# Five passes over the feed-forward weights, and a rearranged attention chain, in a transformer block on eight cores

### What is the reference?

```python
xc = x.reshape(N, Ls, 32, 64)
q, k, v = split(einsum('nlck,cki->nlci', xc, Wqkv) + bqkv)   # xc of layernorm(x)
scores = einsum('nlcd,nled->nldce', q, k) / 8
attn = softmax(scores, axis=-1)
ctx = einsum('nldcm,nlcd->nldm', attn, v).transpose(0, 1, 3, 2)
a = einsum('nlck,ko->nlco', ctx, Wout) + bout
x = x + layernorm(a)
y = silu(layernorm(x) @ w_gate.T) * (layernorm(x) @ w_up.T) @ w_down.T
x = x + layernorm(y)
```

### What was edited?

- The feed-forward work goes over the tokens in five windows of 3, 3, 3, 4 and 3 chunks, so matmuls, evictions and the final norm are 384 wide in four windows and 512 in one. Each window is a full pass over the weights, 480 pieces in place of 384.
- The first piece comes at operation 51. For 160 steps nine pieces come with every five operations, then two with each.
- For the first 51 operations TensorE adds all 32 blocks of the exponentials itself, and VectorE takes no part in the row sums. From there on VectorE does all of it, as before from operation 66.
- VectorE evicts q and v with one addition of the bias per 128x512 bank; ScalarE evicted them as eight 128x128 activations, and still does so for k.
- The norms behind a chunk's attention are in steps 1 to 3 of the next chunk (before: 1 to 6), the norm of the next input in steps 5 and 6 (before: 0 and 1). VectorE issues `scores` of the next operation ahead of the shifts, the residual and the normed values.
- 78 of the 96 copies are issued ahead of the first piece, the other 18 with it and the pieces behind it, one for each.

```diff
+WCH = (3, 3, 3, 4, 3)
+NW = len(WCH)
+C0 = [sum(WCH[:w]) for w in range(NW)]
-FFN0 = 70
-NSTEP = FFN0 + 64 * NW
+FFN0 = 51
-NZ = 66
+NZ = 51
+NCOPY = 96
+AHEAD = 78
+def first_piece(g):
+    s = max(g - FFN0, 0)
+    return min(9 * s // 5 if s < 160 else 288 + 2 * (s - 160), 96 * NW)
+NSTEP = FFN0 + 160 + (96 * NW - 288) // 2
+def direct(c):
+    return c < WCH[0] or c in (12, 15)
+def width(w):
+    return 128 * WCH[w]
...
         def row_total(n):
-            tensor.wait_ge(v_z, n + 1)
+            tensor.wait_ge(a_exp, n + 1)
...
-            z = zs_sb.ap().rearrange("p (j e t) -> p e j t", j=2, e=16)
-            for e in range(16):
+            z = es(n).rearrange("p (j e t) -> p e j t", j=2, e=32)
+            for e in range(32):
                 mm = tensor.matmul(out=fps[2 + n % 2].ap()[:, 0:128], lhsT=ident_sb.ap(),
-                                   rhs=z[:, e], start=(e == 0), stop=(e == 15))
+                                   rhs=z[:, e], start=(e == 0), stop=(e == 31))
...
                 for ft in range(NFT):
-                    mm = tensor.matmul(out=fps[fb + i].ap(),
+                    mm = tensor.matmul(out=fps[fb + i].ap()[:, 0:width(w)],
                                        lhsT=ring_sb[t % NR].ap()[:, ft * 128:(ft + 1) * 128],
-                                       rhs=xn2v[:, :, ft, :],
+                                       rhs=xn2v[:, 0:WCH[w], ft, :],
                                        start=(ft == 0), stop=(ft == NFT - 1))
...
+        def qv(c, u):
+            dst, bias = (q_sb[c % 2], bq_sb) if u < 6 else (v_sb[c % 2], bv_sb)
+            vector.wait_ge(p_qkv, 8 * c + u + 1)
...
+            for b in range(2):
+                cp = 8 * (u % 2) + 4 * b
+                op = vector.tensor_add(
+                    out=dst.ap()[:, cp * T:(cp + 4) * T].rearrange("p (i t) -> p i t", i=4),
+                    in0=mps[b].ap().rearrange("p (i t) -> p i t", i=4),
+                    in1=bias.ap()[:, cp:cp + 4].unsqueeze(2).broadcast_to([128, 4, T]))
+            op.then_inc(v_qkv, 1)
...
         for g in range(NSTEP):
             c, k = divmod(g, 16)
-            if k == 1 and c + 1 < NC:
+            if 12 <= k and c + 1 < NC:
+                qv(c + 1, k - 8)
+            if k == 2 and 1 <= c <= NC:
+                norm_math(3, c - 1)
+            elif k == 3 and 1 <= c <= NC:
+                norm_math(2, c - 1)
+            elif k == 6 and c + 1 < NC:
                 norm_math(1, c + 1)
...
             if g + 1 < NOP:
                 scores(g + 1)
+            if k == 2 and 1 <= c <= NC:
+                norm_shift(3, c - 1)
+                residual(c - 1)
+            elif k == 3 and 1 <= c <= NC:
+                norm_shift(2, c - 1)
+                normed_res(c - 1)
+            elif k == 6 and c + 1 < NC:
+                norm_shift(1, c + 1)
+                normed_in(c + 1)
...
-            if g < NOP:
+            if NZ <= g < NOP:
                 row_sums(g)
...
-        for n in range(96):
+        for n in range(AHEAD):
             cast(n)
...
         for t in range(NR, 192 * NW, 2):
...
             tile(t)
+            n = AHEAD + t // 2 - 2
+            if n < NCOPY:
+                cast(n)
```

More of the change, by code:

```diff
@@ L28, with window_step, window_of, spilled @@
 NCAST = 8
-def atoms(g):
[L33 to L37, removed]
+NCOPY = 96
[4 more added lines that the diff above has]
+NSTEP = FFN0 + 160 + (96 * NW - 288) // 2
+STEP_OF = [g for g in range(NSTEP) for _ in range(first_piece(g), first_piece(g + 1))]
+WSTEP = [STEP_OF[96 * w] for w in range(NW)] + [NSTEP]
+def atoms(g):
+    return [divmod(x, 96) for x in range(first_piece(g), first_piece(g + 1))]
+def window_step(g):
+    w = max(v for v in range(NW) if WSTEP[v] <= g or v == 0)
+    return w, g - WSTEP[w]
+def window_of(c):
+    return max(w for w in range(NW) if C0[w] <= c)
+def direct(c):
+    return c < WCH[0] or c in (12, 15)
+def width(w):
+    return 128 * WCH[w]
+def spilled(c):
+    return 16 * (c // NX + 1)
 def piece(a):
@@ L131, in build_program @@
     d_spill = [S_(f"d_spill{i}") for i in range(NX)]
-    d_stage = [S_(f"d_stage{i}") for i in range(3)]
+    d_stage = {c: S_(f"d_stage{c}") for c in range(NC) if not direct(c)}
     d_xn2 = [S_(f"d_xn2{i}") for i in range(3)]
@@ L284, in gate_up @@
                     if h == 0:
-                        if w > 0:
-                            for cl in range(3):
+                        for cl in range(WCH[w]):
+                            if direct(C0[w] + cl):
+                                tensor.wait_ge(v_xn2, 2 * (C0[w] + cl + 1))
+                            else:
                                 tensor.wait_ge(d_xn2[cl], 16 * w)
-                        tensor.wait_ge(v_xn2, 2 * (4 * w + 4))
                     if n >= 2:
@@ L427, in normed_res @@
             vector.tensor_sub(out=xn, in0=xn, in1=bc(b_sb[2])).then_inc(v_xn2, 1)
+        def qv(c, u):
+            dst, bias = (q_sb[c % 2], bq_sb) if u < 6 else (v_sb[c % 2], bv_sb)
+            vector.wait_ge(p_qkv, 8 * c + u + 1)
+            if c == 0 and u == 4:
+                vector.wait_ge(d_bias, 64)
+            if c >= 2 and u == 4:
+                vector.wait_ge(v_s, 16 * (c - 1))
+            elif c >= 2 and u == 6:
+                vector.wait_ge(v_u, 16 * (c - 1))
+            for b in range(2):
[5 more added lines that the diff above has]
+            op.then_inc(v_qkv, 1)
         def scores(n):
@@ L483, in gated @@
             n, pb, fb = 64 * w + h, h % 2, 2 * (h % 2)
-            hs = h % 32
+            hs, wn = h % 32, width(w)
+            m = m_sb[pb].ap()[:, 0:wn]
             vector.wait_ge(a_sig, 3 * n + 3)
-            vector.tensor_mul(out=m_sb[pb].ap(), in0=m_sb[pb].ap(),
-                              in1=fps[fb].ap()).then_inc(v_t1, 1)
+            vector.tensor_mul(out=m, in0=m, in1=fps[fb].ap()[:, 0:wn]).then_inc(v_t1, 1)
             vector.wait_ge(p_tile, 192 * w + 2 * (h + 16 * (h // 32)) + 2)
@@ L501, in add_half @@
                 vector.wait_ge(a_y2, 16 * w + 16)
-            vector.tensor_add(out=y, in0=y, in1=fps[dt % 2].ap()).then_inc(v_y2, 1)
+            vector.tensor_add(out=y, in0=y, in1=fps[dt % 2].ap()[:, 0:width(w)]).then_inc(v_y2, 1)
         def out_math(w):
-            n0 = 4 * w
+            n0, wn = 4 * w, width(w)
+            mean, var = mean4_sb.ap()[:, 0:wn], e1_sb.ap()[:, 0:wn]
             vector.wait_ge(p_st4, 16 * w + 16)
-            vector.tensor_scalar_mul(out=mean4_sb.ap(), in0=fps[2].ap(),
+            vector.tensor_scalar_mul(out=mean, in0=fps[2].ap()[:, 0:wn],
@@ L533, in final @@
                 vector.wait_ge(d_out, 16 * n)
-            vector.tensor_add(out=outs_sb.ap(), in0=x2s_sb[dt % 2].ap(),
+            vector.tensor_add(out=outs_sb.ap()[:, 0:wn], in0=x2s_sb[dt % 2].ap()[:, 0:wn],
                               in1=y).then_inc(v_fin, 1)
         def last_tile(dt):
-            y = y2_sb.ap()[:, dt * W:(dt + 1) * W]
+            wn = width(NW - 1)
+            y = y2_sb.ap()[:, dt * W:dt * W + wn]
             if dt == 0:
                 vector.wait_ge(v_ln4, 4 * NW)
-                for i in range(4):
+                for i in range(WCH[-1]):
                     vector.wait_ge(d_last[i], 16)
-            vector.tensor_mul(out=y, in0=y, in1=a4_sb.ap()).then_inc(v_end, 1)
+            vector.tensor_mul(out=y, in0=y, in1=a4_sb.ap()[:, 0:wn]).then_inc(v_end, 1)
             vector.wait_ge(v_end, 3 * dt + 1)
-            vector.tensor_sub(out=y, in0=y, in1=b4_sb.ap()).then_inc(v_end, 1)
+            vector.tensor_sub(out=y, in0=y, in1=b4_sb.ap()[:, 0:wn]).then_inc(v_end, 1)
             vector.wait_ge(v_end, 3 * dt + 2)
@@ L548, in last_tile @@
                 vector.wait_ge(d_end[dt % 8], 16)
-            vector.tensor_add(out=end_slot(dt).rearrange("p (c t) -> p c t", c=4),
-                              in0=y.rearrange("p (c t) -> p c t", c=4),
+            vector.tensor_add(out=end_slot(dt).rearrange("p (c t) -> p c t", t=T),
+                              in0=y.rearrange("p (c t) -> p c t", t=T),
                               in1=end_x2(dt)).then_inc(v_end, 1)
@@ L591, in dve_program @@
                 ffn(*at[0])
-            w, r = divmod(g - FFN0, 64)
-            if 1 <= w < NW and 4 <= r < 20:
+            w, r = window_step(g)
+            if 1 <= w and 4 <= r < 20:
                 final(w - 1, r - 4)
[L595 to L601, removed]
         ffn(*atoms(NSTEP - 1)[1])
@@ L618, in in_squares @@
                 scalar.wait_ge(p_st[1], c)
[L619 to L622, removed]
+            if c >= 2 and direct(c - 2):
+                scalar.wait_ge(p_st[2], c - 1)
+            elif c >= 2:
+                scalar.wait_ge(d_stage[c - 2], 16)
             squares(1, c, xb_sb[c % NX])
         def out_squares(c):
-            scalar.wait_ge(p_st[1], min(c + 3, NC))
-            if c + 2 >= NC:
-                scalar.wait_ge(d_stage[(c - 1) % 4], 16 * ((c - 1) // 4))
```

(107 more changed lines are left out.)

125 lines of the change are left out of this document (61 added, 64 removed).

### What does the profiler show before the change?

How to read it: one execution, slowest core, us unless ns; L and a number is a source line. 1 busy time by engine, 2 the same in 40 slices (tenths; PEclk the granted TensorE clock), 3 DMA queues, 4 the chain that set the end, 5 groups by cost and what they waited for, 6 DMA issues and landing times.

```text
span 3631.2 us, 53240 instructions; the slowest of 8 cores (3621.1 to 3631.2 us)
## 1 busy us (share of the span) xinstructions
PE 3282.2 (90%) x18080; PEld 1557.3 (43%) x18080; DVE 2475.0 (68%) x2875; ACT 2014.5 (55%) x2905; POOL 260.4 (7%) x503
## 2 busy tenths in 40 slices
PE   3555558999999999999999999999999999999996
PEld 2333333444444444444444444444444444444442
DVE  4998898886888688886788788986888223101113
ACT  5887786675676556665666556565765122112210
POOL 1110100000000000000000000000000000000000
PEclk8666668999999999999999999999999999999998
DMA  9999954565655656675656657655556579766664
GB/s 125 116 117 114 117 75 108 131 144 136 145 135 140 157 126 158 149 158 134 148 131 142 149 132 169 149 144 140 139 134 162 135 156 188 162 155 151 151 151 139
DMA packets 157129, 509.47 MB, mean 140 GB/s; under 512 B 41792, under 2 KB 41792, under 8 KB 155200
## 3 DMA queue, kind: packets, MB, share of 16 engines
q0 software_dynamic: 60960, 261.68, 48.9%
q1 hardware_dynamic: 60048, 212.40, 15.5%
q10 hardware_dynamic: 35856, 31.99, 2.7%
HBM read 737.77 MB, written 80.22 MB: 225 GB/s over the span
## 4 chain that ended last, share of the span: by engine, by line
PE 76%; DVE 9%; issue 7%; ACT 6%; DMA 1%; DVEq 0%; ACTq 0%; POOLq 0%
PE fps L302 43%; PE fps L323 25%; PE acc L248 5%; DVE es_sb L439 2%; ACT es_sb L692 2%; DVE zs_sb L449 2%; ACT k_sb L675 1%; PE mps L183 1%; PE mps L229 1%; PE mps L178 1%; DVE es_sb L478 1%; DVE zs_sb L455 1%; ACT q_sb L675 1%; DMA ring_sb<-wgH 1%; ACT v_sb L675 1%
## 5 line engine op out<-in xcount | busy, mean ns | idle before, releaser
L302 PE MATMUL fps<-xn_sb,ring_sb 128*128 128x512 bf16 x8192 | 1809.9, 381 | 10.5 <-DVE e_sb L513 5.6
L302 PEld LDWEIGHTS fps<-xn_sb,ring_sb 128*128 128x128 bf16 x8192 | 791.2, 98 | 1007.2 <-issue 85.9
L692 ACT ACTIVATE es_sb<-es_sb 128x4096 bf16<-128x4096 bf16 x256 | 927.2, 3622 | 333.0 <-DVE es_sb L439 325.5
L323 PE MATMUL fps<-gated_sb,ring_sb 128*128 128x512 bf16 x4096 | 900.8, 379 | 0.0
L323 PEld LDWEIGHTS fps<-gated_sb,ring_sb 128*128 128x128 bf16 x4096 | 395.6, 98 | 490.4 <-issue 23.1
L478 DVE TENSOR_TENSOR es_sb<-es_sb,u_sb 128x4096 bf16<-128x4096 bf16 x256 | 586.8, 2292 | 28.0 <-DVE u_sb L474 1.9
L439 DVE TENSOR_TENSOR es_sb<-q_sb,k_sb 128x4096 bf16<-128x4096 bf16 x256 | 584.7, 2284 | 30.5 <-ACT q_sb L675 19.2
L486 DVE TENSOR_TENSOR m_sb<-m_sb,fps 128x512 bf16<-128x512 bf16 x256 | 175.7, 686 | 490.2 <-ACT m_sb L723 489.2
L715 ACT ACTIVATE e_sb<-fps 128x512 f32<-128x512 f32 x256 | 152.3, 595 | 434.1 <-PE fps L302 410.0
L248 PE MATMUL acc<-es_sb,wout_sb 128*64 128x512 bf16 x2048 | 311.0, 431 | 85.3 <-DVE es_sb L478 66.7
L449 DVE TENSOR_TENSOR zs_sb<-es_sb 128x2048 bf16<-128x2048 bf16 x256 | 312.1, 1219 | 17.0 <-ACT es_sb L692 17.0
(11 more groups left out here) (65 smaller groups left out, 1443.2 us busy)
## 6 DMA issues: line engine op xcount, KB each, us to landing
ring_sb<-wc SPq DMA_DIRECT2D x384, 512.0 KB, 4.9
ring_sb<-wgH POOLq DMA_DIRECT2D x256, 512.0 KB, 6.2
ring_sb<-wdH POOLq DMA_DIRECT2D x128, 512.0 KB, 6.2
wc<-wuH POOLq DMA_DIRECT2D x64, 512.0 KB, 38.8
wc<-wdH POOLq DMA_DIRECT2D x32, 512.0 KB, 39.0
yT<-outs_sb ACTq DMA_DIRECT2D x48, 256.0 KB, 6.0
xb_sb<-xH POOLq DMA_DIRECT2D x16, 512.0 KB, 11.5
x2h<-xb_sb ACTq DMA_DIRECT2D x16, 512.0 KB, 6.7
```

What stands on the lines that cost most here:

```text
L302: mm = tensor.matmul(out=fps[fb + i].ap(), lhsT=ring_sb[t % NR].ap()[:, ft * 128:(ft + 1) * 128], rhs=xn2v[:, :, ft, :], start=(ft == 0), ...
L323: mm = tensor.matmul(out=fps[dt % 2].ap(), lhsT=ring_sb[t % NR].ap()[:, sh * 128:(sh + 1) * 128], rhs=gated_sb.ap()[:, ht * W:(ht + 1) * W ...
L692: scalar.activation(out=es(n), in_=es(n), func=AF.Exp, scale=0.125).then_inc(a_exp, 1)
```

### How fast was the old version?

| what | before |
|---|---|
| time, median of 3 runs | 3631.64 us (3629.72 to 3883.55) |
| the profiled execution: time, span of the slowest core | 3632.8 us, 3631.2 us |
| TensorE busy | 3282.2 us (90%) |
| VectorE busy | 2475.0 us (68%) |
| ScalarE busy | 2014.5 us (55%) |
| GpSimd's DMA queue, share of 16 engines' span | 48.9% |
| SyncE's DMA queue, share of 16 engines' span | 15.5% |
| chain that ended last | PE 76%, DVE 9%, issue 7%, ACT 6%, DMA 1% |

### What did the forecast say?

It took the kernel as bound in two stages: a lead with full DMA engines, then TensorE nearly always busy. 3631 - 130 (lead) + 28 (moved operations) + 50 (copies) + 25 (VectorE, last pass) - 5 (tail) is about 3600 us, range 3540 to 3660.

### Did it help?

Change in run time: +2.2%.

The changed kernel takes 3713.0 us against 3632.3: 1.0222 times the time before, 95% interval 1.0199 to 1.0246. It is slower, by about 2%. (Some executions of most kernels here fell into a slower state; ratios and profiles leave those out, and a median in microseconds that still holds one is given only where it is within 3 us of the median without it.)

What follows compares the result with a forecast made beforehand.

Steps and rivals of the forecast that it cites:

- The lead: Stretch until the first feed-forward matmuls: cut from 70 operations to 51, ended by weight copies near 430 us; gives back some 130.
- Narrower matmuls cost nothing by themselves: Feed-forward passes: the number of columns is unchanged, so the narrower matmuls add no time themselves.
- The operations moved behind the lead: After the first piece: 19 operations, 1.05 us each for their eight matmuls and about 0.5 for the rest, add 28 us.
- The late copies: First 18 pieces: 18 copies make each need about 9.3 us of DMA where TensorE needs 6.5; some 50 us.
- The last pass and VectorE: Behind the lead: VectorE at about 9.9 us of an 11 us step, and the last pass's DMA, together about 25 us.
- The way for a slower end: 160 joint steps at VectorE's pace, 12 us not 11, last pass waiting for weights: about 3720 us; slower 0.08.

### Why was the prediction wrong?

It forecast 3600 us, a small gain; 3713.0 was measured, outside its range.

**The lead: right.** It said that the copies of the weights, not VectorE, would end the shorter lead, near 430 us, and so give back some 130. The first piece starts at 426.49 us, 133.2 us sooner, after 60.78 us of waiting for its weight tile. TensorE had been idle since about 365.7; the prediction had VectorE alone ready near 370.

**Narrower matmuls cost nothing by themselves: right.** With three quarters of the weight bytes left out from the second window on, the last window, which has no attention beside it, took 504.3 us; three quarters of the 673.7 us that the 512-wide one took before is 505.

**The operations moved behind the lead: not measured.** The prediction put 19 operations at 1.05 us and about 0.5 for the rest, 28 us (the product is 29). No run prices them alone.

**The late copies: right in kind, somewhat small.** The 18 copies moved behind the first piece were put at 50 us. With those copies left out the kernel took 3648.3 us in place of 3713.0, so they cost 65. The working held: the first 18 pieces took 9.2 us each (165.2 us) where 9.3 was said, and 6.1 (110.4 us) without the copies where 6.5 was said. The copies had bought about 86 us in the lead (an estimate: 18 at 4.8).

**The last pass and VectorE: the step that failed.** The prediction put the weights of the last pass and VectorE's load in the joint steps (one attention operation with 1.8 pieces of feed-forward work), "at about 9.9 us of a step of 11", together at about 25 us. The first alone costs 31: the last window's 535.1 us fall to 504.3 when a quarter of the bytes is moved. The second is larger. VectorE has 10.3 us of work on the mean, near what was said, but a joint step takes 12.06 us and not 11. Behind the lead the prediction added 103 us in all, and the stage grew by 217.4; the 29 for the moved operations, 65 for the copies and 31 for the last pass leave about 92 for the joint steps (an estimate, as the parts need not add up). Taking about 1.4 us of VectorE's work out of each operation (three folds of the row sums left out) made the second and third window 50.6 us shorter and the kernel 69 us faster, at 1.0032 times the time before. Three quarters of the weight bytes left out shortened the same two windows by 8.6 us, and half of ScalarE's exponential by 8.9. So it is VectorE's work that holds the joint steps, far more than the weights or ScalarE. The error was to take a mean of about 10 us of 11 as room enough. The mean hides steps that need more: taken one by one, 25 of 105 steps in the second and third window hold more than 11 us of VectorE work and last 14.2 us on the mean, the other 80 last 11.4. TensorE's accumulation, which stands in order ahead of the next piece, waited 36.6 us for VectorE in these windows, and 8.0 with the folds left out. The way for a slower end that the prediction named, a step of 12 us, at about 3720 us, is what came about; the prediction gave a slower end a chance of 0.08.

**The main cause of the outcome.** With four passes of 512 put back, and the rest of the change kept, the kernel took 3622.7 us, 0.9975 times the time before. The five passes with their earlier start cost the 90 us from there to 3713.0: they shorten the lead by 88.8 us (515.29 to 426.49) and the tail by 5.5, and lengthen the stage between by 184.9 (3070.1 to 3255.0). TensorE's columns are the same in number, so what is saved in the lead could be kept only if TensorE stayed full behind it. Instead the steps went from 12.45 us before to 12.06 us where TensorE alone would need about 11 (an estimate: 1.8 pieces at 504.3 / 96 us, 1.05 for the accumulation, 0.5 for the rest); taking the three folds from VectorE brought them to 11.6. The late copies (65 us) and the last pass's weights (31 us) come on top.

**What the rest of the change brought.** With four passes the lead was 44.4 us shorter than before, but the three windows with attention beside them were 9.2, 13.5 and 13.9 us longer. Moving only the eviction of q and v back to ScalarE in the five-pass kernel shortened two windows by 7.6 us, so a part of that may be this eviction; what the tighter order of the norms costs by itself was not run.

**What stays open.** Leaving out the folds takes away both VectorE's time and a piece of the path from exponential to `weigh` (the multiplication by v over the sum); no run separates the two. The trace of the changed kernel speaks for the time: in the second and third window VectorE's waits list none for ScalarE's exponential or for its inverse of the sum, the largest being 27.5 us for TensorE and 26.5 for ScalarE's part of the gating. Against it stands that moving the eviction of q and v off VectorE, 33 us less work there and 57 more on ScalarE, gained only 7.6 us. Without the folds a step is still 11.6 us and not 11; the rest is not assigned. The parts (65, 31, 69 us) were each measured alone and need not add up.

### What carries over to other kernels?

Starting the bound engine sooner pays only if it stays full afterwards: before cutting the work of a step on one engine, look at the engine that would be next, and at its fullest steps rather than its mean. Here VectorE at 10.3 us was enough to hold a step of 11 at 12. Work moved out of a DMA-bound lead, like the 18 copies, comes due where it lands: it gave back about three quarters of what it had bought (65 us of an estimated 86).

### What did the runs show of the hardware that was not expected?

In the joint steps, which VectorE held, the supply of weights mattered little even at a DMA share of 0.79: with a quarter of the weight bytes the share fell to 0.29 and two windows became 8.6 us shorter, of 1286.3. In the last window, where no attention runs beside the pieces and the share was 0.90, the same cut was worth 31 us of 535.1. The same ring of four tiles was nearly enough in the one and too little in the other.

In the lead TensorE was granted a higher clock after the change. At 100 to 300 us, before:

```profile
100.00:300.00 200.00, 111.52 (x976) 76.68 (x976) 180.54 (x142) 164.93 (x237) 20.54 (x42) 0.68 1.00 114
```

and after, where TensorE adds all 32 blocks of the row sums:

```profile
100.00:300.00 200.00, 130.16 (x1560) 98.66 (x1560) 177.08 (x147) 159.32 (x177) 20.02 (x41) 0.86 1.00 114
```

The granted clock, as a share of the upper of its two levels (2.4 GHz; the lower is 1.2), is 0.86 where it was 0.68, with 1,560 matmuls in place of 976. Twice the matmuls for a row sum were not twice as long: 2.25 us an operation (81.1 us for 36, in 100 to 330 us) against 1.58 before (90.1 us for 57, in 100 to 500 us), 236 ns for one matmul on the mean against 277. How much of that is the clock was not separated.
